# A new program for layer 0's attention: two heads side by side in 64-row halves

**Trace summary.** How to read it: one execution, slowest core, us unless ns; L and a number is a source line. 1 busy time by engine, 2 the same in 40 slices (tenths; PEclk the granted TensorE clock), 3 DMA queues, 4 the chain that set the end, 5 groups by cost and what they waited for, 6 DMA issues and landing times. The chain is left out here.

```text
span 1369.1 us, 32649 instructions
## 1 busy us (share of the span) xinstructions
PE 1129.1 (82%) x10271; PEld 640.5 (47%) x10271; DVE 1001.3 (73%) x2442; ACT 772.5 (56%) x1743; POOL 539.7 (39%) x530
## 2 busy tenths in 40 slices
PE   5668989989899995442999982699999899999677
PEld 4124443434444333442999971245455455455233
DVE  3758889898897974773777755678888888877265
ACT  1347777777777873221666640156666566666355
POOL 1123443434434343774555555053353353310122
PEclk8579999999999997555999995599999999999699
DMA  6473334333243421332888851332232232221001
GB/s 229 132 240 95 105 87 127 105 110 104 79 135 105 112 69 38 116 116 94 240 253 248 252 175 31 83 100 74 61 99 79 55 99 76 58 85 37 8 17 46
DMA packets 128623, 149.64 MB, mean 109 GB/s; under 512 B 17847, under 2 KB 101336, under 8 KB 128152
## 3 DMA queue, kind: packets, MB, share of 16 engines
q1 hardware_dynamic: 123836, 139.87, 34.2%
q0 software_dynamic: 4096, 8.40, 2.1%
q10 hardware_dynamic: 610, 0.34, 0.1%
HBM read 92.30 MB, written 55.47 MB: 108 GB/s over the span
## 5 line engine op out<-in xcount | busy, mean ns | idle before, releaser
L1019 DVE TENSOR_REDUCE l_mx<-l_score 128x1 f32<-128x512 f32 (+3 forms) x1024 | 549.0, 582 | 121.5 <-PE l_score L744 67.9
L945 ACT ACTIVATE l_probs<-l_shifted 128x384 f32<-128x384 f32 (+3 forms) x1024 | 446.7, 479 | 234.1 <-PE l_shifted L760 159.7
L741 PE MATMUL l_score<-l_k_stack,l_q_stack 72*128 72x512 bf16 (+3 forms) x1024 | 358.5, 356 | 22.1 <-DMA l_k_stack<-l_parts_dram 11.6
L757 PE MATMUL l_shifted<-l_q_stack,l_k_stack 75*128 75x384 bf16 (+3 forms) x1024 | 334.4, 328 | 36.7 <-ACT l_probs L945 22.9
L1165 POOL TENSOR_TENSOR l_masked<-l_probs,consts 128x512 f32<-128x512 f32 x128 | 139.7, 1092 | 273.7 <-ACT l_probs L945 273.7
L757 PEld LDWEIGHTS l_shifted<-l_q_stack,l_k_stack 75*128 75x128 bf16 x1024 | 99.4, 98 | 233.3 <-ACT l_probs L945 127.0
L775 PE MATMUL l_o<-l_probs,l_v_aug 128*32 128x384 f32 (+3 forms) x1792 | 157.7, 424 | 0.7 <-ACT l_probs L945 0.4
L741 PEld LDWEIGHTS l_score<-l_k_stack,l_q_stack 72*128 72x128 bf16 x1024 | 101.9, 100 | 103.3 <-DVE l_mx L1019 26.9
L1797 POOL TENSOR_TENSOR ex_hid_lo<-ex_hid,ex_hid_hi 128x512 f16<-128x512 f32 x78 | 90.2, 1157 | 88.0 <-ACT ex_hid_hi L1724 88.0
L744 PE MATMUL l_score<-consts_bf 128*128 128x128 bf16 x512 | 115.3, 226 | 0.0
L760 PE MATMUL l_shifted<-consts_bf 128*128 128x128 bf16 x512 | 113.4, 222 | 0.0
(11 more groups left out here) (233 smaller groups left out, 1985.2 us busy)
## 6 DMA issues: line engine op xcount, KB each, us to landing
slots_dram<-zeros SPq DMA_DIRECT2D x32, 640.0 KB, 4.2
ex_w_in<-w_dram SPq DMA_DIRECT2D x39, 512.0 KB, 4.1
l_q_stack<-l_parts_dram SPq DMA_DIRECT2D x192, 96.0 KB
l_k_stack<-l_parts_dram SPq DMA_DIRECT2D x192, 96.0 KB
l_parts_dram<-l_parts SPq DMA_DIRECT2D x32, 384.0 KB, 3.0
ex_w_out<-w_dram SPq DMA_DIRECT2D x39, 256.0 KB, 3.9
w_dram<-ds_w_stage SPq DMA_DIRECT2D x8, 768.0 KB, 3.5
ex_rows<-slots_dram SPq DMA_DIRECT2D x39, 128.0 KB, 3.1
```

Of the source, the lines that this page charges most:

```text
L741: last = nc.tensor.matmul(bank_of_unit[:, 0:cols], q_stack[0:ROWS, h, qt * P:(qt + 1) * P], k_stack[0:ROWS, h, 0:cols], start=True, stop=n ...
L757: last = nc.tensor.matmul(dst[:, lo:T], k_stack[0:SHIFT + 3, h, kt * P:(kt + 1) * P], q_stack[0:SHIFT + 3, h, lo:T], start=True, stop=not ...
L945: nc.scalar.activation(probs[:, kt, i, lo:T], shifted_ps[i % 2][:, lo:T], ACT.Exp).then_inc(exp_done, 1)
L1019: nc.vector.tensor_reduce(mx[:, g % 2, i * NT + qt:i * NT + qt + 1], score_ps[SCORE_BANK[i * NT + qt]][:, 0:cols], AX.X, ALU.max, negate=T ...
```

**Timings so far.**

| what | value |
| --- | --- |
| time, median of 3 runs | 1368.11 us (1365.14 to 1369.98) |
| the profiled execution | 1370.92 us, span 1369.1 us |
| whole span: PE, DVE, ACT, POOL busy | 1129.1, 1001.3, 772.5, 539.7 us |
| 120 to 220 us: PE, DVE, ACT, POOL busy | 90.43, 87.02, 75.05, 40.30 us |
| 220 to 320 us: PE, DVE, ACT, POOL busy | 89.61, 88.37, 74.09, 41.69 us |
| granted TensorE clock in these two stretches | 1.00 and 1.00 of full speed |
| 900 to 1200 us: PE, DVE, ACT, POOL busy | 284.10, 245.62, 180.31, 133.44 us |

**Reference program.**

```python
x = L0_attn_content                                  # (8, 512, 128) f32
h = _layernorm(x, axis=-1) * (1 + ca) + sa
# _L0_attn_ref(h, Wq, Wk, Wv), HEADS = 16, HEAD_DIM = 8:
Q = (content @ Wq).reshape(b, n, HEADS, HEAD_DIM)    # K, V likewise
scores = jnp.einsum('bqhd,bkhd->bhqk', Q, K) / math.sqrt(HEAD_DIM)
alpha = jax.nn.softmax(scores, axis=-1)
alpha = jnp.where(causal, alpha, jnp.zeros((), dtype=alpha.dtype))
Y = jnp.einsum('bhqk,bkhd->bqhd', alpha, V).reshape(b, n, d)
x = x + ga * Y
# then: layer 0 mixture of experts, layer 1 attention (a causal softmax), layer 1 units
```

**Patch.** Layer 0's attention gets a program of its own. Each score keeps six part products instead of nine, 48 rows (51 with the maxima), and two heads stand in one stack at partitions 0 and 64. Two heads' scores go to two neighbouring PSUM banks and one VectorE reduce takes both maxima. The late exponentials and their sums are gone: every shifted product and exponential has all 512 columns, and the denominator matmuls take them. GpSimd splits the maxima before the turn with four small operations, and VectorE only copies the turned parts. GpSimd also makes the middle part of Q and K, and normalises x (in layer 1 too). The sums of a step stay between the following step's second and third shifted products; one score pair stands before them and one at the step's end. The diff, cut:

```diff
-            attention_phase(k, 0)
+            full_attention_phase(k)
...
+    def normalise_on_pool(self, pool, b):
+        nc, k = self.k.nc, self.k
+        pool.wait_ge(self.rstd_ready, b + 1)
+        pool.wait_ge(self.hn_transposed, b)
+        pool.sem_inc(self.hn_free, 1)
+        xb = k.x[:, bass.ds(b * NT, NT), :]
+        nc.gpsimd.tensor_tensor(self.hn[:], xb, self.mv[:, :, 0:1].to_broadcast([P, NT, D]), ALU.subtract).then_inc(self.hn_ready, 1)
+        pool.wait_ge(self.hn_ready, b * NT + 1)
+        nc.gpsimd.tensor_tensor(self.hn[:], self.hn[:], self.rstd[:, :, None].to_broadcast([P, NT, D]), ALU.mult).then_inc(self.hn_ready, NT - 1)
...
+    PAIRS = H // 2
+    BLOCKS = 6
+    ROWS0 = BLOCKS * HD
+    HALF = 64
+    LEAD0 = 4
...
+        score_ps = [ctx.enter_context(nc.psum_tensor(f"l0_score{i}", [P, 2, 512], F32)) for i in range(2)]
+        shifted_ps = [bank(f"shifted{i}") for i in range(2)]
+        o_ps = bank("o")
+        turn_ps = bank("turn")
+        turn_bf = turn_ps[:].bitcast(BF16)
...
+            def store_parts(b):
+                sp.wait_ge(lo_ready, b * 2 + 1)
+                for lo, n in ((0, 3), (3, 2), (5, 1)):
+                    sp.dma_start(parts_dram[b, 0, lo:lo + n].rearrange("c p t -> p c t"), parts[:, 0, 0:n]).then_inc(parts_stored, 16)
+                sp.wait_ge(lo_ready, b * 2 + 2)
+                for c, (lo, n) in enumerate(((0, 3), (3, 2), (5, 1))):
+                    sp.dma_start(parts_dram[b, 1, lo:lo + n].rearrange("c p t -> p c t"),
+                                 parts[:, 1, c:c + 1].to_broadcast([P, n, T])).then_inc(parts_stored, 16)
+            def stack(b, g, prior):
+                if prior:
+                    sp.wait_ge(exp_done, (b - 1) * UNITS + (g + 1) * HG * NT)
+                for side, dst in ((0, q_stack), (1, k_stack)):
+                    src = parts_dram[b, side].rearrange("c (d i e) t -> e (c d) i t", d=HD, e=2)
+                    for e in range(2):
+                        sp.dma_start(dst[HALF * e:HALF * e + ROWS0, 2 * g:2 * g + 2, :], src[e, :, 2 * g:2 * g + 2, :]).then_inc(stacked[g], 16)
+            def stack_shift(b, g):
+                sp.wait_ge(shift_ready, before(b, g) + 1)
+                for e in range(2):
+                    for c in range(3):
+                        row = HALF * e + ROWS0 + c
+                        at = c * HG * NT + e * 2 * NT
+                        sp.dma_start(q_stack[row:row + 1, 2 * g:2 * g + 2, :].rearrange("c i (q t) -> c (i q) t", t=P),
+                                     shift[at:at + 2 * NT, :]).then_inc(shift_stacked[g], 16)
...
+            def score(b, pair, qt, warm):
+                n = b * PAIR_UNITS + pair * NT + qt
+                if pair % 2 == 0 and qt == 0:
+                    pe.wait_ge(stacked[pair // 2], (b + 1) * 64)
+                if warm:
+                    pe.wait_ge(max_taken, n - 1)
+                for e in range(2):
+                    rows = slice(HALF * e, HALF * e + ROWS0)
+                    last = nc.tensor.matmul(score_ps[qt % 2][:, e, :], q_stack[rows, pair, qt * P:(qt + 1) * P], k_stack[rows, pair, :],
+                                            start=True, stop=True)
+                last.then_inc(score_ready, 1)
+            def shifted(b, g, kt, i, warm):
+                n = b * UNITS + g * HG * NT + kt * HG + i
+                if kt == 0 and i == 0:
+                    pe.wait_ge(shift_stacked[g], (b + 1) * 96)
+                if warm:
+                    pe.wait_ge(exp_done, n - 1)
+                rows = slice(HALF * (i % 2), HALF * (i % 2) + ROWS0 + 3)
+                pair = 2 * g + i // 2
+                nc.tensor.matmul(shifted_ps[i % 2][:], k_stack[rows, pair, kt * P:(kt + 1) * P], q_stack[rows, pair, :], start=True,
+                                 stop=True).then_inc(shifted_ready, 1)
+            def sum_tile(b, g, kt):
+                u = b * TILES0 + g * NT + kt
+                if kt == 0:
+                    if g > 0 or not isinstance(b, int) or b > 0:
+                        pe.wait_ge(o_taken, before(b, g))
+                    if g == 0:
+                        pe.wait_ge(v_stored, b + 1)
+                pe.wait_ge(exp_done, (u + 1) * HG)
+                def heads(lhs, rhs, lo, hi, m, start, stop):
+                    for i in range(HG):
+                        ins = nc.tensor.matmul(o_ps[32 * i:32 * i + m, lo:hi], lhs(i), rhs(i), start=start, stop=stop,
+                                               skip_group_check=True, tile_position=(0, 32 * i))
+                    return ins
+                past = (kt + 1) * P
+                heads(lambda i: k.c["den_col"], lambda i: probs[:, kt, i, 0:past], 0, past, 32, kt == 0, False)
+                if kt + 1 < NT:
+                    heads(lambda i: v_aug[:, kt, HG * g + i, :], lambda i: probs[:, kt, i, past:T], past, T, 32, False, False)
+                pe.wait_ge(diag_masked, u + 1)
+                last = heads(lambda i: v_aug[:, kt, HG * g + i, 0:HD], lambda i: masked[:, kt % 2, i, :], kt * P, past, HD, False, kt == NT - 1)
+                last.then_inc(summed, 1)
+            def turn_max(b, g):
+                pe.wait_ge(split_step, SPLIT * (before(b, g) + 1))
+                nc.tensor.transpose(turn_bf[:, 0:P], mx_parts[:, g % 2, :], k.cbf[:, 0, :]).then_inc(max_turned, 1)
...
+            def slot(b, g, prev, following, ahead):
+                s = fronted(b, g, following, ahead)
+                led = lead_group(b, g, following)
+                for j in range(NT):
+                    lead = lead_units(b, g, j, following)
+                    shifted(b, g, j, 0, prev or j > 0)
+                    shifted(b, g, j, 1, prev or j > 0)
+                    for unit in lead[0:1]:
+                        score(*unit, True)
+                    if j == 0 and g == 3 and s is not None:
+                        pe.wait_ge(y_ready, before(b, g) - 1)
+                        norm.transpose(pe, s, turn_ps)
+                    if j == 0 and g == 0 and s is not None:
+                        pe.wait_ge(proj_taken, s * 2 + 1)
+                        project(s, 1, turn_ps[:])
+                    if j == 1 and led:
+                        if s is not None and g == 3:
+                            pe.wait_ge(hT_ready, s + 1)
+                        elif s is not None and g == 0:
+                            pe.wait_ge(proj_taken, (s + 1) * 2)
+                        elif s is not None and g == 1:
+                            pe.wait_ge(v_taken, s + 1)
+                        elif prev:
+                            pe.wait_ge(y_ready, before(b, g) - 1)
+                        turn_max(*led)
+                    if j > 0:
+                        sum_tile(b, g, j - 1)
+                    elif prev:
+                        sum_tile(*prior_group(b, g), NT - 1)
+                    shifted(b, g, j, 2, True)
+                    shifted(b, g, j, 3, True)
+                    for unit in lead[1:2]:
+                        score(*unit, True)
+                    if prev and j == 1:
+                        if led:
+                            pe.wait_ge(shift_ready, before(*led) + 1)
+                        else:
+                            pe.wait_ge(y_ready, before(b, g) - 1)
+                        turn_sums(*prior_group(b, g))
+                    if j == 2 and g in (0, 3) and s is not None:
+                        if prev:
+                            pe.wait_ge(y_ready, before(b, g))
+                        else:
+                            pe.wait_ge(shift_ready, 2)
+                        if g == 3:
+                            pe.wait_ge(hT_ready, s + 1)
+                            project(s, 0, turn_ps[:])
+                        else:
+                            project_v(s)
...
+            def exponential(b, g, kt, i, warm):
+                n = b * UNITS + g * HG * NT + kt * HG + i
+                if i == 0 and warm:
+                    act.wait_ge(summed, before(b, g) * NT + kt - NT + 1)
+                act.wait_ge(shifted_ready, n + 1)
+                nc.scalar.activation(probs[:, kt, i, :], shifted_ps[i % 2][:], ACT.Exp).then_inc(exp_done, 1)
...
+            def pair_max(b, pair, qt, warm=True):
+                g = pair // 2
+                dve.wait_ge(score_ready, b * PAIR_UNITS + pair * NT + qt + 1)
+                if pair % 2 == 0 and qt == 0 and warm:
+                    dve.wait_ge(split_step, SPLIT * (before(b, g) - 1))
+                nc.vector.tensor_reduce(mx[:, g % 2, :, pair % 2, qt], score_ps[qt % 2][:], AX.X, ALU.max, negate=True).then_inc(max_taken, 1)
+            def take_shift(b, g, prior):
+                dve.wait_ge(max_turned, before(b, g) + 1)
+                if prior:
+                    prior_b, prior_g = prior_group(b, g)
+                    dve.wait_ge(shift_stacked[prior_g], (prior_b + 1) * 96)
+                nc.vector.tensor_copy(shift[:], turn_bf[0:3 * HG * NT, 0:P]).then_inc(shift_ready, 1)
...
```

(50 more changed lines are left out.)

291 lines of the change are left out of this document (added).

**Forecast.** VectorE was to stop binding, leaving layer 0's mask-to-mask loop: 51.8 + 1.9 + 2 = 55.7 us a batch, 2.1 less, so 17 us in eight batches plus 3 us for layer 1; 1348 us, range 1318 to 1374.

**After the run.** Run time went up by 3.6%.

The kernel became slower: 1419.07 us (1413.1 to 1422.12, 4 runs) against 1369.05 us before (1365.14 to 1377.98, 4 runs), a ratio of 1.0361, 95% interval 1.0315 to 1.0407. The profiled execution has a span of 1410.9 us. Layer 0's attention carries the loss: the first instruction of the stage after it starts at 534.1 us in the trace of before and at 585.5 us in the trace of after, 51.4 us later. Of these, 4.0 us are there before the first mask (65.8 and 69.8 us), and what made them was not followed. From that first instruction to the end the two traces have 835.0 and 825.4 us.

A forecast was written before the change was run, and what follows sets the result against it.

The forecast's parts named there:

- 17 us less from layer 0: Layer 0's attention: 2.1 us less per batch, 17 us in eight batches.
- I charge 2 us of delayed masks: GpSimd in layer 0's attention: most new work fits its idle time; delayed masks add 2 us a batch.
- 57.8 us a batch: Layer 0's attention before the change: sixteen exponentials' steps of 3.61 us on average, from 83 masks in 300 us.
- 55.7 us: Layer 0's attention after: forecast batch of 51.8 us in wide steps, 1.9 us side step, 2 us delayed masks.
- The slower case: GpSimd's work delays masks nearly one for one: batch about 62 us, kernel about 1400 us; chance of slower 0.19.
- GpSimd's 9 us per batch: Layer 0's attention: casts, a normalisation and 16 small operations add some 9 us a batch to GpSimd between masks.
- VectorE stops binding and the loop stays: Layer 0's attention: VectorE, called fullest at 88% busy, loses about 9 of 51 us per batch; the mask-to-mask loop then limits.
- the wide loop: Layer 0's attention: the mask-to-mask loop with 512-wide exponentials, 3.24 us, taken for every step, 51.8 us for sixteen.
- The side step's 1.9 us: Layer 0's attention: the step carrying a batch's side work, 5.15 us before, adds 1.9 us to the sixteen wide steps.
- Layer 1's 3 us: Layer 1: 3 us less for the kernel, as its normalisation also leaves VectorE.

**Why the prediction was wrong.**

The forecast was 17 us less from layer 0 and 3 us less from layer 1, 1348 us; the kernel took 1419.07 us, 50 us more than before. In layer 0's attention a batch runs in sixteen steps of four exponentials; below, a step's length is the time from one mask on GpSimd to the next.

- **Main cause: TensorE waits, ahead of the sums, for a normalisation that moved to GpSimd.** Six times in the run TensorE comes to the transposes of the next batch's normalised rows, which the new program puts before the sums of a step. GpSimd first makes the mask (1.09 us) and then normalises in two passes of 1.04 us, so TensorE runs no matmul for 2.74 us, and sums, shifted products, exponentials and maxima all stand behind it. That step went from 4.30 to 8.10 us and the next from 3.96 to 5.32. With nothing changed but the place of the transposes, moved behind the sums as in the kernel before, these steps took 4.29 and 3.77 us and the kernel 1377.5 us: by these times 41.5 of the 50 us came back, and in the traces the start of the next stage gained 34.1 of the 51.4 us that it had lost. What the new place would have cost with VectorE normalising was not run.
- **The step that failed: "I charge 2 us of delayed masks".** The forecast took GpSimd's new work as something that could only delay masks in GpSimd's own queue, and let its idle time swallow the rest. It never asked who waits for each new product, and where that wait stands in the other engine's order. The diff showed it: the transposes stand between the second and the third shifted product of a step, ahead of the sums. In place of the 2 us, the waiting step and the one behind it grew by 3.80 + 1.36 = 5.2 us a batch. No sum passed the waiting transposes in the trace. Of the Trainium skill, "TensorE: Matmul & The Clock Gate", section "Step-by-step: what each phase is for", bears on this: matmuls stay in program order, and only weight loads are pulled ahead. The trace agrees.
- **A second term was put at nothing: the side work of the other steps.** The forecast made every step 3.24 us long, with 1.9 us more for one of them. In the kernel before, nine ordinary steps took 3.18 us on the mean, and six further steps with side work together 4.7 us more than ordinary ones. These 4.7 us are in the 57.8 us a batch that the forecast started from and not in the 55.7 us that it ended with, and it did not say what would make them go. With them its sum would have been about 60.4 us, slower than before; 60.0 us is what a batch took with the transposes moved.
- **The slower case was the wrong mechanism near the right size.** The forecast named a time of about 1400 us if GpSimd's 9 us per batch delayed the masks one for one. The 9 us were about right: GpSimd was busy for 120.25 us over 83 steps before and 144.88 us over 73 after (120 to 420 us), which makes 8.6 us more a batch. But with the transposes moved, GpSimd does all of that work in the same order, and the kernel lies within 1% of the one before. The queue's delay of the masks wasn't the cause.
- **The clock was not in the sum at all.** The rows of before show full clock through most of layer 0's attention. In the new one the granted clock fell from 1.00 to 0.68 in the stretches after the wait, and 512-column denominators took 1.94 us there. With three full-row projections put into the wait the clock stayed at 1.00 through the waiting step in all six batches, the denominators took 1.07 us and the kernel 1406.1 us, 13 us less, with the wait still in place. So about 13 of the 41.5 us (in the two steps of a middle batch 2.5 of 5.2 us) are the clock that fell with the wait.
- **"VectorE stops binding and the loop stays": half right.** VectorE did empty (87 us busy of 100 before, 64 to 71 after). But it was not the fullest engine, as the forecast said: the page before has TensorE busy for 90.43 us where VectorE has 87.02, and it was TensorE's order that decided the time. Nor was the wide loop a gain. It was forecast at 3.24 us and measured at 3.33, and the ordinary steps of before took 3.18, so each lost 0.15 us. With the first 128 columns left out in three of four steps, and the wait left in, the kernel took 1397.9 us, 21 us less; that kernel leaves those keys out of the denominators altogether, so the 21 us are what the columns cost.
- **The side step's 1.9 us held at full clock.** The step at each batch's start went from 5.15 to 6.59 us, at a granted clock of 0.74 (342.8 to 349.4 us). In the second batch of the same execution it ran at 1.00 and took 5.29 us. The kernel with the columns left out shows the same split, 5.03 us at 1.00 and 6.27 us at 0.72. So 1.3 of the 1.4 us are the clock here too, and not the side work. Moving the transposes didn't give this back: the step took 6.41 us then, at 0.73 in the third batch. What made the clock fall there was not tested; TensorE stands for 1.67 us in that step as well, ahead of the sums, until VectorE has read a projection.
- **Layer 1's 3 us can't be told.** From the end of the experts to the start of the units the trace of before has about 475 us; six profiles with the normalisation on GpSimd have 468 to 481 us. A profile of each isn't enough for a term of this size.

What is left of the loss with the transposes moved is about 8 us by the kernel's times, and 17.3 us at the start of the next stage in its trace. Two costs stand in that trace: ordinary steps of 3.36 us instead of 3.18, and 6.41 instead of 5.15 us at each batch's start. With the first 128 columns left out as well the kernel took 1370.2 us, level with before, though the step at the batch's start was still 6.30 us. The two savings don't add up: the next stage starts 34.1 us earlier with the transposes moved, 24.6 us earlier with the columns left out, and 51.6 us earlier with both. Part of the difference is a wait for the next batch's stack at the end of the second group, whose step took 3.32, 4.20 and 5.20 us in the three.

**What to carry to other kernels.**

When work moves to another engine, look less at that engine's idle time than at who waits for the product, and at what stands behind that wait in the waiting engine's own order. A wait costs what it holds up: here the same GpSimd work and the same transposes took 41.5 us more with the transposes ahead of the sums than behind them. And an average step is no baseline for a loop: split it into ordinary steps and steps with side work before counting a gain, and carry the side work over into the new sum.

**What the runs showed of the hardware that was not expected.**

- A wait of TensorE that was filled with matmuls could still be followed by the lower clock. With twelve 48-row bfloat16 matmuls in it (2.83 us, 3.10 of 3.30 us busy) the granted clock was 0.69 in the stretch behind it in the fourth batch, and the step took 8.07 us in the third to sixth batches; in the second batch the same filling was followed by 1.00 and a step of 6.72 us. With three 128-row float32 projections (2.84 us) in the same place the step ran at 1.00 in all six batches, in 6.71 to 6.73 us. The two fillings differ in their rows and in their type at once, so the runs don't tell which of these counts. The Trainium skill, "TensorE: Matmul & The Clock Gate", section "HAM oscillation — how this bites in real kernels", tells of a wait that throttles the engine again so that the next burst starts slow. The unfilled wait here agrees: 2.74 us without a matmul were followed by 0.68.
- Two 48-row score matmuls in the two halves of the array took 0.38 us together at 325.08 us, and one of 72 rows took 0.38 us before, so the halves do overlap. What that alone was worth in time was not measured.
- One reduce over two heads' scores took 1.22 us on the mean, and two single ones back to back 1.29 us in the timeline of before (at 251.72 us), so pairing the maxima saved 0.07 us a pair.
